# Turning the row maxima of an attention kernel in 32x32 squares on VectorE

## What was changed

Before, TensorE multiplied npart by the identity, in two products per job (one for each 128 queries), into a bank of the ring ST; ScalarE copied the bank to nT, and two transfers sent nT to max_rows in rows of 128 elements. Now GpSimd writes the parts into one tile of 32 columns (16 used, the others set to zero once), VectorE transposes this tile in 32x32 squares into nT, and four transfers send nT in rows of 32 elements. The wait for the transfer that read nT last moves from GpSimd and ScalarE to VectorE, GpSimd waits for the transpose before last, and the job takes no bank of ST.

```diff
--- before.py
+++ after.py
@@ -37,6 +37,8 @@
 ROWS = P // 2
 SHIFT = ROWS - PARTS
 COLUMN_TILE = 32
+SQUARE = 32
+BLOCKS = P // SQUARE
 SCALE = float(np.float32(1.0 / np.sqrt(D)))
 MASKED = -1e30
 LOWEST = -3e38
@@ -292,13 +294,13 @@
 
 
 def in_bank(name):
-    return name not in NO_BANK and name[0:2] not in ("ln", "xb", "sq", "ss") and name[0:3] != "rms" and name[0:5] not in ("route", "quant") \
+    return name not in NO_BANK and name[0:2] not in ("nT", "ln", "xb", "sq", "ss") and name[0:3] != "rms" and name[0:5] not in ("route", "quant") \
         or name == "router"
 
 
 def for_act(name):
 
-    return name[0:2] in ("nT", "xT", "yT", "ga") or name[0:3] in ("key", "val", "prT", "a1T", "a2T") or name[0:4] == "ctxT" \
+    return name[0:2] in ("xT", "yT", "ga") or name[0:3] in ("key", "val", "prT", "a1T", "a2T") or name[0:4] == "ctxT" \
         or name in ("qc0", "q0", "k0", "qc1")
 
 
@@ -478,8 +480,8 @@
         probs = sb("probs", [P, P_RING, HQ * T])
         mx = sb("mx", [P, 2, HQ * QT * 4])
         nm = sb("nm", [P, 2, QT, HQ])
-        npart = sb("npart", [P, 2, QT, PARTS, HQ])
-        nT = sb("nT", [COLUMN_TILE + PARTS * HQ, 2, P])
+        npart = sb("npart", [P, 2, SQUARE])
+        nT = sb("nT", [P, 2, SQUARE])
         yt = sb("yt", [P, 2, T])
         rden = sb("rden", [P, QT, HQ])
         yx = [sb(f"yx{i}", [P, QT, H, D]) for i in range(2)]
@@ -542,7 +544,7 @@
         quad_scored = sem("quad_scored")
         self_scored = sem("self_scored")
         mean_ready, rstd_ready, xn_ready = ([sem(f"{n}{i}") for i in range(4)] for n in ("mean_ready", "rstd_ready", "xn_ready"))
-        nm_ready, nparts_ready = sem("nm_ready"), sem("nparts_ready")
+        nm_ready, nparts_ready, nT_ready = sem("nm_ready"), sem("nparts_ready"), sem("nT_ready")
         max_in = [sem(f"max_in{i}") for i in range(2)]
         masked, probs_free = sem("masked"), sem("probs_free")
         yt_ready, y_ready = sem("yt_ready"), sem("y_ready")
@@ -552,7 +554,7 @@
         e_ready, wts_ready, tg_ready = sem("e_ready"), sem("wts_ready"), sem("tg_ready")
 
         counted = [act_full, act_free, dve_full, dve_free, ctx_in, x_in, stored, kparts_ready, *kx_in, *q_in, *qparts_ready, quad_scored,
-                   self_scored, *mean_ready, *rstd_ready, *xn_ready, nm_ready, nparts_ready, *max_in,
+                   self_scored, *mean_ready, *rstd_ready, *xn_ready, nm_ready, nparts_ready, nT_ready, *max_in,
                    masked, probs_free, yt_ready, y_ready, *xb_ready, *ssq_ready, *rms_ready, a1_ready,
                    a2_ready, sq_ready, h2_ready, e_ready, wts_ready, tg_ready]
 
@@ -625,7 +627,7 @@
         POOL_SET, DVE_SET, ACT_SET = 4, 3, 3
         SENT = 16 * 2
         COPIES = 16 * 2
-        MAX_OUT, MAX_IN = 16 * QT, 16 * 2
+        MAX_OUT, MAX_IN = 16 * BLOCKS, 16 * 2
 
 
         @block.sync
@@ -718,13 +720,14 @@
                     sp.dma_start(product_rows(dst, parity, slice(0, H // 2)), src[:, parity:H:2, :]).then_inc(q_in[which], 16)
 
             def maximum_out(t, phase, name, job):
-                hold(act_free, t.act(name))
+                hold(nT_ready, t.before(phase, job.layer, *NJ, job.number + 1 + BASE))
                 k = job.number % 2
                 hold(max_in[k], t.before(phase, job.layer, MAX_IN * NJ[0] // 2, MAX_IN * NJ[1] // 2,
                                          MAX_IN * (job.number // 2) + BASE))
-                for q in range(QT):
-                    rows = slice(COLUMN_TILE * q, COLUMN_TILE * q + PARTS * HQ)
-                    sp.dma_start(max_rows[k, :, q * P:(q + 1) * P], nT[rows, k, :]).then_inc(max_out[k], 16)
+                dst = max_rows[k].rearrange("c (q b j) -> b (c q) j", b=BLOCKS, j=SQUARE)
+                for b in range(BLOCKS):
+                    rows = slice(SQUARE * b, SQUARE * b + PARTS * HQ * QT)
+                    sp.dma_start(dst[b], nT[rows, k, :]).then_inc(max_out[k], 16)
 
             def maximum_in(t, phase, job):
                 k = job.number % 2
@@ -793,6 +796,7 @@
                         link(g.tensor_copy(ident_half[rows, half, :], ident[source, :]))
                         link(g.tensor_copy(causal_half[rows, half, :], causal[source, :]))
                 link(g.memset(ones[:, :], 1.0))
+                link(g.memset(npart[:, :, :], 0.0))
                 for e in range(NE):
                     link(g.memset(index_score[:, e:e + 1], float(NE - e)))
                 for v in (*VX, VS):
@@ -839,11 +843,10 @@
                 k = job.number % 2
                 hold(nm_ready, t.before(phase, job.layer, *NJ, job.number + 1 + BASE))
 
-                hold(max_out[k], t.before(phase, job.layer, MAX_OUT * NJ[0] // 2, MAX_OUT * NJ[1] // 2,
-                                          MAX_OUT * (job.number // 2) + BASE))
-                link(g.tensor_copy(rounded(npart[:, k, :, 0, :]), nm[:, k, :, :]))
-                g.tensor_tensor(npart[:, k, :, 1, :], nm[:, k, :, :], npart[:, k, :, 0, :],
-                                ALU.subtract).then_inc(nparts_ready, 1)
+                hold(nT_ready, max(t.before(phase, job.layer, *NJ, job.number - 1 + BASE), BASE))
+                parts = npart[:, k, 0:PARTS * HQ * QT].rearrange("p (r h t) -> p r t h", r=PARTS, t=QT)
+                link(g.tensor_copy(rounded(parts[:, 0, :, :]), nm[:, k, :, :]))
+                g.tensor_tensor(parts[:, 1, :, :], nm[:, k, :, :], parts[:, 0, :, :], ALU.subtract).then_inc(nparts_ready, 1)
 
             def mask_probs(t, job, tile):
 
@@ -981,14 +984,6 @@
                 a.activation(qpart[:, which % 3, 1, :], MS[:, 0:T], ACT.Identity, bias=v)
                 a.activation(rounded(qpart[:, which % 3, 0, :]), MS[:, 0:T], ACT.Identity, bias=v).then_inc(act_free, 1)
 
-            def turn_maximum(t, phase, name):
-                job = JOBS[int(name[-3])][int(name[-1])]
-                filled(t, name)
-
-                act.wait_ge(max_out[job.number % 2],
-                            t.before(phase, job.layer, MAX_OUT * NJ[0] // 2, MAX_OUT * NJ[1] // 2, MAX_OUT * (job.number // 2) + BASE))
-                a.copy(nT[:, job.number % 2, :], act_bank(t, name)[0:COLUMN_TILE + PARTS * HQ, 0:P]).then_inc(act_free, 1)
-
             def take_values(t, phase, job):
 
                 act.wait_ge(probs_free, t.before(phase, phase, *SLOTS, job.tile0 + job.tiles + P_RING + BASE))
@@ -1014,9 +1009,7 @@
                 if before and before[4] == before[3].tiles - 1:
                     take_values(before[0], before[1], before[3])
                 for t, phase, name in s.names:
-                    if name[0:2] == "nT":
-                        turn_maximum(t, phase, name)
-                    elif name == "s_weights":
+                    if name == "s_weights":
                         scale_queries()
                     elif name == "s_scale":
                         scale_outputs()
@@ -1171,6 +1164,13 @@
                     per_head = mx[:, k, 0:HQ * PARTS].rearrange("p (h r) -> p h r", h=HQ)
                     v.tensor_scalar(nm[:, k, 0, :], per_head[:, :, 0], -1.0, None, ALU.mult)
                     v.tensor_reduce(nm[:, k, 1, :], per_head[:, :, 1:PARTS], AX_X, ALU.max, negate=True).then_inc(nm_ready, 1)
+
+            def turn_maximum(t, phase, job):
+                k = job.number % 2
+                dve.wait_ge(nparts_ready, t.before(phase, job.layer, *NJ, job.number + 1 + BASE))
+                dve.wait_ge(max_out[k], t.before(phase, job.layer, MAX_OUT * NJ[0] // 2, MAX_OUT * NJ[1] // 2,
+                                                 MAX_OUT * (job.number // 2) + BASE))
+                v.transpose(nT[:, k, :], npart[:, k, :]).then_inc(nT_ready, 1)
 
             def divide(t, name):
 
@@ -1347,7 +1347,10 @@
                 for step in s.steps[:EARLY]:
                     maximum(*step)
                 for t, phase, name in s.names:
-                    beside(t, name)
+                    if name[0:2] == "nT":
+                        turn_maximum(t, phase, JOBS[int(name[2])][int(name[4])])
+                    else:
+                        beside(t, name)
                 for step in s.steps[EARLY:]:
                     maximum(*step)
 
@@ -1542,15 +1545,7 @@
                     return
                 full = act_full if for_act(name) else dve_full
                 MS = fill_act(t, name) if for_act(name) else fill_dve(t, name)
-                if name[0:2] == "nT":
-                    job = JOBS[int(name[2])][int(name[4])]
-                    pe.wait_ge(nparts_ready, t.before(phase, job.layer, *NJ, job.number + 1 + BASE))
-                    for q in range(QT):
-                        last = t_.matmul(MS[COLUMN_TILE * q:COLUMN_TILE * q + PARTS * HQ, 0:P],
-                                         npart[:, job.number % 2, q, :, :].rearrange("p r h -> p (r h)"), ident[:, :],
-                                         start=True, stop=True)
-                    last.then_inc(full, 1)
-                elif name[0] == "Y":
```

(1 more changed line is left out.)

## The program it belongs to

```python
x = x + tanh(g_xattn[0]) * (self_attention(ln(x)) + cross_attention(ln(x), ctx)) @ Wp ...
x = x + tanh(g_ffn[0])   * bitlinear_ffn(ln(x))
x = x + tanh(g_xattn[1]) * cross_attention(ln(x), ctx) @ Wo ...
x = x + tanh(g_ffn[1])   * top2_of_8_experts(ln(x))

def attention(q, k, v):
    att = einsum("bhqd,bhkd->bhqk", q, k) * scale      # causal mask in the self attention
    return einsum("bhqk,bhkd->bhqd", softmax(att), v)  # softmax subtracts the row maximum
```

## Where the time went without the edit

| | |
|---|---|
| median of 3 runs | 3392.53 us (3388.26 to 3393.37) |
| the profiled execution's own time | 3394.06 us |
| span of the profiled execution | 3392.3 us |
| granted TensorE clock, mean | 0.982 |
| TensorE busy, matmuls | 3147.3 us, 93% |
| TensorE busy, weight loads (they overlap matmuls) | 1725.6 us, 51% |
| VectorE busy | 2746.9 us, 81% |
| ScalarE busy | 2540.4 us, 75% |
| GpSimd busy | 486.4 us, 14% |
| chain that ended last | TensorE 63%, ScalarE 14%, transfers 8%, VectorE 7%, issue 6% |

### Its profile

How to read it: one execution, slowest core, us unless ns; L and a number is a source line. 1 busy time by engine, 2 the same in 40 slices (tenths; PEclk the granted TensorE clock), 3 DMA queues, 4 the chain that set the end, 5 groups by cost and what they waited for, 6 DMA issues and landing times.

```text
span 3392.3 us, 113608 instructions
## 1 busy us (share of the span) xinstructions
PE 3147.3 (93%) x46796; PEld 1725.6 (51%) x46796; DVE 2746.9 (81%) x4687; ACT 2540.4 (75%) x5344; POOL 486.4 (14%) x980
## 2 busy tenths in 40 slices
PE   5888999999999999999999999999999999999887
PEld 2444554555545455554555545555554555555444
DVE  5667888888888888888888888888888888888784
ACT  2767877778787787777777787787877777787765
POOL 2111111111011111111111011111111111111100
PEclk6989999999999999999999999999999999999999
DMA  5413424323243431424323243431424333342210
GB/s 148 138 54 84 116 82 123 90 84 82 83 121 90 114 91 50 114 81 124 90 88 77 83 122 90 114 91 51 119 75 124 90 92 74 86 117 84 83 28 6
DMA packets 126580, 309.55 MB, mean 91 GB/s; under 512 B 18116, under 2 KB 76152, under 8 KB 126072
## 3 DMA queue, kind: packets, MB, share of 16 engines
q1 hardware_dynamic: 124920, 301.96, 31.7%
q10 hardware_dynamic: 1152, 0.33, 0.0%
HBM read 160.08 MB, written 142.15 MB: 89 GB/s over the span
## 4 chain that ended last, share of the span: by engine, by line
PE 63%; ACT 14%; DMA 8%; DVE 7%; issue 6%; POOL 1%; SPq 1%; DVEq 0%; ACTq 0%; POOLq 0%
PE PV L1461 19%; PE ST L1440 15%; PE MX L1408 11%; ACT probs L1007 9%; PE ST L1389 7%; PE MX L1389 6%; DMA key_rows<-kpart 5%; DVE mx L1152 4%; DMA KX<-key_rows 3%; ACT wide_a L1063 1%; PE MX L1420 1%; PE MX L1414 1%; POOL probs L857 1%; ACT kpart L967 1%; DVE wide_b L1271 1%
## 5 line engine op out<-in xcount | busy, mean ns | idle before, releaser
L1007 ACT ACTIVATE probs<-ST 128x512 f32<-128x512 f32 (+2 forms) x3584 | 1916.8, 587 | 596.2 <-PE ST L1440 589.6
L1152 DVE TENSOR_REDUCE mx<-MX 128x2 f32<-128x804 f32 x2048 | 1957.9, 991 | 303.4 <-PE MX L1408 281.3
L1461 PE MATMUL PV<-probs,VX 128*9 128x256 f32 x13312 | 1040.5, 384 | 1.9 <-issue 0.8
L1440 PE MATMUL ST<-QX,KX 64*128 64x256 f32 (+1 forms) x6656 | 799.4, 314 | 111.0 <-ACT probs L1007 71.7
L1408 PE MATMUL MX<-KX,QX 62*128 62x402 f32 x4096 | 843.4, 400 | 57.9 <-DVE mx L1152 21.3
L1440 PEld LDWEIGHTS ST<-QX,KX 64*128 64x128 f32 (+1 forms) x6656 | 539.8, 182 | 527.6 <-ACT probs L1007 429.4
L1408 PEld LDWEIGHTS MX<-KX,QX 62*128 62x128 f32 x4096 | 405.8, 187 | 357.6 <-issue 148.2
L1461 PEld LDWEIGHTS PV<-probs,VX 128*9 128x9 f32 x13312 | 197.9, 88 | 314.0 <-issue 224.7
L844 POOL CAST npart<-nm 128x8 fp32r<-128x8 f32 x192 | 37.3, 194 | 1150.6 <-DVE nm L1167 900.3
L825 POOL TENSOR_TENSOR kpart<-kpart 128x512 f32<-128x512 f32 (+1 forms) x128 | 132.9, 1038 | 295.7 <-ACT kpart L968 295.6
L857 POOL TENSOR_SCALAR_AFFINE_SELECT probs<-probs 128x512 f32<-128x512 f32 x128 | 81.4, 636 | 649.6 <-ACT probs L1007 649.5
(11 more groups left out here) (189 smaller groups left out, 2613.9 us busy)
## 6 DMA issues: line engine op xcount, KB each, us to landing
key_rows<-kpart SPq DMA_DIRECT2D x64, 1601.0 KB, 8.5
KX<-key_rows SPq DMA_DIRECT2D x256, 400.2 KB, 5.5
query_rows<-qpart SPq DMA_DIRECT2D x128, 256.0 KB, 2.4
QX<-query_rows SPq DMA_DIRECT2D x64, 256.0 KB, 4.4
ctx<-in_ctx SPq DMA_DIRECT2D x32, 384.0 KB
QS<-query_rows SPq DMA_DIRECT2D x32, 256.0 KB, 6.5
KS<-query_rows SPq DMA_DIRECT2D x32, 256.0 KB, 7.7
max_rows<-nT SPq DMA_DIRECT2D x384, 4.0 KB
```

The lines of the kernel that those rows point to most:

```text
L1007: a.activation(probs[0:rows, slot % P_RING, half * cols:(half + 1) * cols], act_bank(t, unit)[0:rows, 0:cols], ACT.Exp).then_inc(act_free, 1)
L1152: v.reduce_max(mx[:, k, first:first + QT * 4 + 1:QT * 4], banks[:, :, 0:MXW[n % 4]], AX_X).then_inc(dve_free, 1)
L1440: last = t_.matmul(banks[half][0:n, pair * (T - lo):(pair + 1) * (T - lo)], score_operand(keys, h, slice(tile * P, tile * P + n)), score_o ...
L1461: last = t_.matmul(PV[32 * j:32 * j + D + 1, lo:T], vals[0:n, tile, h, :], probs[0:n, k % P_RING, at * (T - lo):(at + 1) * (T - lo)], star ...
```

## Expected

The prediction took TensorE, busy 93% of the span, to end most waits where the change acts. Its terms, -76 - 15 + 24 + 12 = -55 us, gave 3337 us, 1.6% faster, between 3302 and 3376 us.

## On the chip

Faster: a run takes 1.4% less time than it did.

The kernel after takes 3349.24 us (median of 4 runs, 3340.11 to 3354.59) against 3392.95 us before (median of 4). The ratio is 0.9863, with a 95% interval from 0.985 to 0.9876: 43.7 us or 1.4% faster, inside the range given, 12 us short of the 3337 us forecast. The profiled execution itself took 3351.54 us.

What follows compares the result with a forecast made beforehand.

Steps and rivals of the forecast that it cites:

- The term for TensorE (76 us): In TensorE's queue: the turning products hold TensorE for 76.2 us in line with other matmuls, and all of that goes.
- The term for the bank (15 us): At the score banks: score products waited 38.7 and 10.2 us on ScalarE's copy; much becomes exponential waits, so 15 us gained.
- The term for VectorE (24 us taken back): On VectorE: 192 transposes of about 0.19 us, 36 us in all, of which two thirds, 24 us, are lost again.
- The transfers were counted as nothing: Two additional transfers per job: small and wanted some slots later, so 0 us.
- The strongest way to the other side: VectorE, held up, releases maxima banks 0.6 us later per job: 115 against 91 us saved, about 3417 us; slower: chance 0.07.
- The 12 us that the prediction took off: In slots where ScalarE's exponentials end last anyway: another 12 us of TensorE's gain does not count.

## Looking back

### Why the prediction was right in its total and wrong in its terms

The forecast was 3337 us, 55 us faster; measured were 3349.24 us, 43.7 us faster. Its direction and about its size were right. Its split was not.

**The main cause is the turn's place in the ring ST.** In the kernel before, the turn of the maxima took one of the three score banks 192 times. The next score product needs two banks, in the ring's order. With the turn in the free bank, these were the two that ScalarE's exponentials were still emptying, so it could not begin until both had run, and ScalarE then stood idle until it filled a bank. Without the turn it needs only the free bank and the one that the first exponentials leave. In the 145 slots in which the turn was the only work beside the exponentials, these came every 1.80 us before and every 1.51 us after (medians over the trace). With a bank taken again, by an 8x8 product and a copy, and the two large products still out, the period was 1.80 us and the kernel took 3396.83 us against 3349.24 us: the whole gain was gone. A copy of the same size from a tile that is no score bank cost 2 us, so ScalarE's time was not on the path. The copy that gives the bank back was mostly not waited for either: in 141 of the 145 slots of the kernel before, the next score product's weight load began before that copy ended.

**The term for TensorE (76 us) was mis-sized.** The prediction took the busy time of the group of turning products as time that TensorE would win. With the products alone put back, and no bank with them, the kernel took 3376.29 us: 27 us. With the bank taken they were worth 7 us (3403.68 against 3396.83 us), with intervals that overlap; the score product then waits for the exponentials anyway. The prediction held that TensorE ends most waits where the change acts; in these slots it was ScalarE's second exponentials. The trace of before already showed that 76 us was too much: at 1020.28 the products start while the value products still run until 1020.47 (1019.85 + 0.62), and the next matmul starts at 1020.60 while they run until 1020.67. Only 0.13 us of the 0.39 us is theirs alone there. (The matmul behind them is a maxima product, and not a value product as the prediction read it.) By busy time the engine won 42.1 us, not 76.2 us. The Trainium skill says on its page "TensorE: Matmul & The Clock Gate", in the section "Step-by-step: what each phase is for", that the drain of one matmul overlaps the fill of the next. These traces are in line with that, 76.2 us of the group against 42.1 us of the engine, as far as modelled ends of matmuls can show it.

**The term for the bank (15 us) was too small.** The prediction went by the 48.9 us of waits of score products that the list puts down to the copy, and reasoned that most would turn into waits for exponentials, which use the same banks. They did not: such waits at the weight loads grew from 430.7 to 449.5 us only. The bank was worth 27 us with the products in, and 48 us with them out. The rows of these waits did not show most of its price: of the 38.7 us at the weight loads, 36.9 us fall in 44 slots in which another product takes a bank of ST as well. In the other slots the price stood among the waits for the exponentials.

**The term for VectorE (24 us taken back) was too large.** With every transpose done twice the kernel took 3354.27 us, 5 us more for 32.5 us of work, with intervals that overlap. VectorE is busy 82% of the time, but these runs show room for nearly all of the transposes.

**The transfers were counted as nothing, and cost about 5 us.** The kernel before with four transfers of 128-byte rows instead of two of 512-byte rows took 3397.3 us, 5 us more, ratio 1.0012 (1.0002 to 1.0022). Transposes and transfers together cost 12 us, by the kernel after with all removed work put back as dead work, which took 3403.68 us (7 to 17 us by the interval).

**The strongest way to the other side did not come about.** It was that VectorE, held up by GpSimd's parts or by earlier transfers, gives the maxima banks back late. VectorE waited 0.2 us in all for GpSimd's parts, and no wait of it for a transfer shows. The waits of maxima products for VectorE did grow, from 132.3 to 156.9 us at their weight loads.

So the errors went against each other: too much for TensorE's matmuls and too little for the bank on one side, too much for VectorE and nothing for the transfers on the other. The 12 us that the prediction took off for slots in which the exponentials end last were not measured by themselves. That the forecast of 55 us came close is in good part luck.

What stays open: why score products wait longer for maxima read back after the change. With four transfers these waits are 24.8 us after, 19.2 us with the products alone put back, and 13.0 us with all removed work put back, where the median period of the slots named above is 1.51, 1.59 and 1.80 us. So they shrink as the slots get longer; that the length of the slots is the cause is not shown. A kernel that hands a product to ScalarE through a bank outside the ring was not tried; that the hand-over does not matter rests on the trace with the 8x8 product, where ScalarE waited for it in 4 of 192 places.

### What to carry to other kernels

Work that borrows a buffer from a ring on the critical loop costs what it delays there, not what it takes on its engines. Ask on which buffers the next product then falls, and what must end before those come free; and compare the period of the loop in a slot with it and in one without. The busy time of a group of matmuls is not by itself time to be won: here it was 76.2 us, and the products cost 27 us. When two removals are made at once, put each back alone and both together, since here taking out one of the two alone brought 7 or 27 us, and both together 54 us.

### What the runs showed of the hardware

- A transpose of 128x32 fp32 elements in 32x32 squares took VectorE 202 ns, and 169 ns when it stood directly behind another one.
- The weight load of a score product that needed the banks of both exponentials started 0.11 or 0.12 us after the second one's end, in 140 of 145 slots of the kernel with the 8x8 product.
- A copy of 40x128 elements took ScalarE 251 ns from a PSUM bank and 289 ns from SBUF; the source in SBUF was not the faster one.
- Four transfers of 16 packets of 128 B per job instead of two of 8 packets of 512 B in the kernel before cost 5 us over its 192 jobs.
